# Routing one-hots, two-step layer norm, and the split of attention between loop and tail, in a fused attention and mixture-of-experts block

**Profile.** How to read it: one execution, slowest core, us unless ns; L and a number is a source line. 1 busy time by engine, 2 the same in 40 slices (tenths; PEclk the granted TensorE clock), 3 DMA queues, 4 the chain that set the end, 5 groups by cost and what they waited for, 6 DMA issues and landing times.

```text
span 152.1 us, 3194 instructions
## 1 busy us (share of the span) xinstructions
PE 135.0 (89%) x1038; PEld 118.7 (78%) x1038; DVE 91.0 (60%) x260; ACT 99.5 (65%) x251; POOL 83.8 (55%) x101
## 2 busy tenths in 40 slices
PE   7699914958999999999999899999979999979792
PEld 2498301537898889899888799988969999969681
DVE  1199499642935572856465576346277446866783
ACT  0349939927678749677675974876895978632430
POOL 7155820078787777777777676656744354731000
PEclk9955796899999999999999999999999999999999
DMA  3998815921111111211111111121101101112896
GB/s 101 317 334 379 369 58 192 347 69 52 41 51 53 52 52 47 60 48 55 49 60 41 49 39 52 34 56 34 52 17 34 41 17 34 39 39 78 274 321 175
DMA packets 10401, 16.01 MB, mean 105 GB/s; under 512 B 1969, under 2 KB 6705, under 8 KB 10257
## 3 DMA queue, kind: packets, MB, share of 16 engines
q1 hardware_dynamic: 5744, 9.64, 18.4%
q0 software_dynamic: 2240, 4.59, 10.3%
q10 hardware_dynamic: 2400, 1.57, 3.6%
HBM read 11.41 MB, written 4.39 MB: 104 GB/s over the span
## 4 chain that ended last, share of the span: by engine, by line
PE 69%; DMA 10%; ACT 6%; DVE 5%; issue 5%; SPq 1%; POOL 1%; DVEq 0%; ACTq 0%; POOLq 0%
PE bank L910 28%; PE bank L920 14%; PE bank L793 4%; PE bank L781 4%; DMA early<-y_rows 4%; PE bank L806 3%; DMA early<-in_xT 3%; PE bank L917 2%; DMA xs<-xn_rows,source 2%; PE bank L816 2%; PE bank L812 2%; PE bank L809 2%; PE bank L941 2%; DMA y_rows<-yx,dest 2%; ACT xn L414 1%
## 5 line engine op out<-in xcount | busy, mean ns | idle before, releaser
L910 PE MATMUL bank<-yx,wx 128*128 128x128 f32 x420 | 52.8, 275 | 1.0 <-ACT yx L483 0.6
L910 PEld LDWEIGHTS bank<-yx,wx 128*128 128x128 f32 x420 | 49.7, 192 | 1.4 <-issue 0.7
L357 POOL DMA_INDIRECT y_rows<-yx,dest x35 | 36.0, 1030 | 25.0 <-ACT yx L498 21.0
L351 POOL DMA_INDIRECT xs<-xn_rows,source x35 | 34.1, 974 | 20.4 <-DVE source L626 10.3
L696 DVE SCALAR_TENSOR_TENSOR silu<-silu,bank 128x384 f32<-128x384 f32 x35 | 19.4, 553 | 39.0 <-ACT silu L492 39.0
L920 PE MATMUL bank<-w2T,hT 128*128 (+1 forms) x210 | 29.7, 277 | 0.8 <-DVE hT L700 0.7
L920 PEld LDWEIGHTS bank<-w2T,hT 128*128 128x128 f32 (+1 forms) x210 | 26.2, 191 | 2.0 <-issue 1.9
L467 ACT COPY wx<-w13T 128x704 f32 x35 | 27.0, 773 | 1.0 <-issue 1.0
L492 ACT ACTIVATE silu<-bank 128x384 f32<-128x384 f32 x35 | 17.1, 490 | 10.9 <-PE bank L910 10.5
L498 ACT COPY yx<-bank 128x256 f32<-128x256 f32 (+1 forms) x35 | 12.7, 364 | 14.9 <-PE bank L920 14.8
L700 DVE TENSOR_TENSOR hT<-silu,bank 128x384 f32<-128x384 f32 x35 | 19.4, 554 | 1.2
(11 more groups left out here) (138 smaller groups left out, 196.9 us busy)
## 6 DMA issues: line engine op xcount, KB each, us to landing
w13T<-in_w13T SPq DMA_DIRECT2D x1, 2816.0 KB, 9.6
early<-y_rows SPq DMA_DIRECT2D x8, 256.0 KB, 5.3
w2T<-in_w2T SPq DMA_DIRECT2D x1, 1536.0 KB, 8.5
acc<-in_x ACTq DMA_DIRECT2D x4, 256.0 KB, 7.8
xn_rows<-xn SPq DMA_DIRECT2D x4, 256.0 KB, 2.8
out<-acc SPq DMA_DIRECT2D x8, 128.0 KB, 2.0
xs<-xn_rows,source POOLq DMA_INDIRECT x35, 2.6
y_rows<-yx,dest POOLq DMA_INDIRECT x35, 2.3
```

The source lines that it names most:

```text
L351: nc.gpsimd.indirect_dma_start(out=xs[:, j % XR, :], out_offset=None, in_=xn_rows[:, :], in_offset=bass.IndirectOffsetOnAxis(ap=source[:, ...
L357: nc.gpsimd.indirect_dma_start(out=y_rows[:, :], out_offset=bass.IndirectOffsetOnAxis(ap=dest[:, j:j + 1], axis=0), in_=yx[:, j % YR, 0:D] ...
L910: last = nc.tensor.matmul(dst[j % 2][:, cs], wx[:, j % 2, w, cs], xsT(j), start=True, stop=True)
```

**Starting point.**

| | before |
|---|---|
| median of 3 runs (lowest, highest) | 155.14 us (153.2, 156.15) |
| the profiled execution, its span | 153.88 us, 152.1 us |
| TensorE (matmul) busy | 135.0 us, 89% |
| ScalarE, VectorE, GpSimd busy | 99.5, 91.0, 83.8 us |
| TensorE's share of the chain that ended last | 69% |
| TensorE busy in 17 to 29 us, granted clock | 6.83 of 12 us, 0.84 |
| first expert matmuls begin | 34.20 us |
| TensorE busy in 37 to 60 us | 22.89 of 23 us |
| TensorE busy in 85 to 115 us | 28.30 of 30 us |
| TensorE busy in 134 to 152 us | 12.82 of 18 us |
| last result tile leaves ScalarE | 134.18 us |

**Task.**

```python
xn = layernorm(x)                                  # no gain, no bias
# attention block: normalises once more, with gain and bias
a = layernorm(xn) * ln_g + ln_b
q, k, v = split(a @ w_qkv + b_qkv)
k = k * sigmoid(a @ w_gate + b_gate)
q, k = elu(q) + 1, elu(k) + 1
num = (tril(q @ k.T)) @ v
den = sum(q * cumsum(k)) + 1e-6
attn = num / den @ w_proj + b_proj
# experts
w, idx = top_k(softmax(xn @ gate_w.T), 2); w = w / sum(w)
y = sum_k w_k * ((silu(xn @ w1[e_k].T) * (xn @ w3[e_k].T)) @ w2[e_k].T)
out = x + attn + y
```

**Change tried.**

- `count`, `hot_lo` and `hot_hi` are laid out with the pair index innermost, so that all operands of the comparisons are f16 with step 1; `count` is filled for 16 tiles by one iota.
- `hot_hi` times the token number is one VectorE multiplication instead of 16 ScalarE copies. The number is signed, negative for second choices, so one product of 39 columns replaces two for the first choices; `source` and `dest` are derived from its sign. `xn_rows` has one row more in front.
- Layer norm: GpSimd normalises groups 0 and 1 tile by tile in one instruction each instead of subtracting the mean first for all groups; ScalarE does groups 2 and 3 with a bias. `inverse_of` comes earlier, `gained(0)` ahead of `normed(2)`.
- Warm-up matmuls between the steps are (7, 2, 3, 2, 3, 4, 1) instead of (7, 2, 3, 6, 6), the last used twice.
- On TensorE group 0's projections go ahead of the one-hot products; the transposes and the gate of group 1 move out of the loop to behind them; the wait for w2 moves from ahead of the loop to the first `down`.
- 6 chunks of attention are in the loop (entries 4, 6, 8, 10, 14, 18) instead of 9, so 10 follow it, with scores two ahead.
- `diag` is made only for the 10 tiles that TensorE sums (20 instead of 32 matrices), in loop turns without other ScalarE extras; `raised` and `qk_of` are one turn later.

```diff
-WARM_UP = (7, 2, 3, 6, 6)
+WARM_UP = (7, 2, 3, 2, 3, 4, 1)
-ENTRY = {4: 0, 6: 1, 8: 2, 10: 3, 12: 4, 14: 5, 16: 6, 18: 7, 21: 8}
+ENTRY = {4: 0, 6: 1, 8: 2, 10: 3, 14: 4, 18: 5}
-IN_LOOP = 9
+IN_LOOP = 6
...
-        hot_lo = sb("hot_lo", [P, NA, P], F16)
-        hot_hi = sb("hot_hi", [P, 2, NA, NS], F16)
+        hot_lo = sb("hot_lo", [P, P, NA], F16)
+        hot_hi = sb("hot_hi", [P, 2, NS, NA], F16)
...
-        SCORE_BANK = [bank[0]] * IN_LOOP + [bank[6] if c % 2 else bank[0] for c in range(IN_LOOP, NT)]
+        SCORE_BANK = [bank[0]] * IN_LOOP + [bank[0] if c % 2 else bank[6] for c in range(IN_LOOP, NT)]
...
             def normed(g):
-                gs = slice(4 * g, 4 * g + 4)
-                pool.wait_ge(moved_set, g + 1)
+                pool.wait_ge(x_in[g], 16)
+                pool.wait_ge(minus_mean_set, g + 1)
                 pool.wait_ge(inv_set, g // 2 + 1)
-                nc.gpsimd.tensor_tensor(xn[:, gs, :], xn[:, gs, :], bcast_d(inv[:, 0, gs]), ALU.mult).then_inc(xn_set[g], 1)
+                for t in range(4 * g, 4 * g + 4):
+                    nc.gpsimd.tensor_scalar(xn[:, t, :], acc[:, t, :], minus_mean[:, t:t + 1], inv[:, 0, t:t + 1],
+                                            ALU.add, ALU.mult).then_inc(xn_set[g], 1)
...
-            def tokens_of(t):
-                nc.scalar.activation(hot_hi[:, 0, t:NA:NT, :], hot_hi[:, 1, t:NA:NT, :], ACT.Copy,
-                                     scale=token_no[:, t:t + 1]).then_inc(hot_token_set, 1)
...
-            inverse_of(1)
-            nc.vector.tensor_tensor(hot_hi[:, 1, :, :], count[:, 0:NS].unsqueeze(1).to_broadcast([P, NA, NS]),
-                                    part[:, 1, :].unsqueeze(2).to_broadcast([P, NA, NS]), ALU.is_equal).then_inc(hot_hi_set, 1)
+            nc.vector.tensor_tensor(hot_hi[:, 1, :, :].rearrange("p s (k t) -> p s k t", k=TOP_K),
+                                    count[:, 0:NS, :].unsqueeze(2).to_broadcast([P, NS, TOP_K, NT]),
+                                    part[:, 1, :].rearrange("p (k t) -> p k t", k=TOP_K).unsqueeze(1).to_broadcast([P, NS, TOP_K, NT]),
+                                    ALU.is_equal).then_inc(hot_hi_set, 1)
+            nc.vector.tensor_tensor(hot_hi[:, 0, :, :], hot_hi[:, 1, :, :], token_no[:, :].unsqueeze(1).to_broadcast([P, NS, NA]),
+                                    ALU.mult).then_inc(hot_token_set, 1)
             for k in (1, 0):
                 ks = slice(k * NT, (k + 1) * NT)
-                nc.vector.tensor_tensor(hot_lo[:, ks, :], count[:, :].unsqueeze(1).to_broadcast([P, NT, P]),
-                                        part[:, 0, ks].unsqueeze(2).to_broadcast([P, NT, P]), ALU.is_equal).then_inc(hot_lo_set, 1)
+                nc.vector.tensor_tensor(hot_lo[:, :, ks], count[:, :, :], part[:, 0, ks].unsqueeze(1).to_broadcast([P, P, NT]),
+                                        ALU.is_equal).then_inc(hot_lo_set, 1)
...
-            for k in (1, 0):
-                pe.wait_ge(hot_lo_set, TOP_K - k)
-                for t in range(NT):
-                    a = k * NT + t
-                    if k:
-                        pe.wait_ge(hot_token_set, t + 1)
-                    last = nc.tensor.matmul(INVERSE_BANK[:, 0:(1 + k) * NS].rearrange("p (w s) -> p w s", w=1 + k), hot_lo[:, a, :],
-                                            hot_hi[:, 0:1 + k, a, :], start=a == NT, stop=a == NT - 1)
-            last.then_inc(inverse_ready, 1)
-
             key_of(0)
             pe.wait_ge(wvp_set, 2)
             query_of(0)
             pe.wait_ge(route, 3)
             value_of(0)
+
+            pe.wait_ge(hot_token_set, 1)
+            for k in (1, 0):
+                pe.wait_ge(hot_lo_set, TOP_K - k)
+                for t in range(NT):
+                    a = k * NT + t
+                    last = nc.tensor.matmul(INVERSE_BANK[:, 0:NS], hot_lo[:, :, a], hot_hi[:, 0, :, a], start=a == NT, stop=a == NT - 1)
+            last.then_inc(inverse_ready, 1)
+            pe.wait_ge(xn2T_set, 1)
+            turn_xn2(1)
+            warm_up(WARM_UP[5])
+            pe.wait_ge(xn2T_set, 2)
+            pe.wait_ge(gate_set, 1)
+            gate_of(1)
+            warm_up(WARM_UP[6])
...
-                if step == 0:
+                if step == 0 and g > 1:
...
-            pe.wait_ge(w2_in, 16)
             for j in range(FULL):
...
+                    pe.wait_ge(w2_in, 16)
...
             for c in range(IN_LOOP, NT):
-                if c + 1 < NT:
-                    scores(c + 1)
                 numerator(c)
+                if c + 2 < NT:
+                    scores(c + 2)
```

More of the change, by code:

```diff
@@ L54, in build @@
     out_t = out.rearrange("a (t p) d -> p (a t) d", p=P)
-    xn_rows = nc.dram_tensor("xn_rows", [T, D], F32)
-    xn_view = xn_rows[:, :].rearrange("(p t) d -> p t d", p=P)
+    xn_rows = nc.dram_tensor("xn_rows", [1 + T, D], F32)
+    xn_view = xn_rows[1:, :].rearrange("(p t) d -> p t d", p=P)
     y_rows = nc.dram_tensor("y_rows", [YROWS + NS * P, D], F32)
@@ L77, in build @@
         tile_no = sb("tile_no", [1, NEB * EB, E])
-        count = sb("count", [P, P], F16)
-        token_no = sb("token_no", [P, NT])
+        count = sb("count", [P, P, NT], F16)
+        token_no = sb("token_no", [P, NA], F16)
         none = sb("none", [P, (NT + 1) * E], BF16)
@@ L111, in build @@
         again = sb("again", [P, NT])
+        shift = sb("shift", [P, HALF])
         warm = sb("warm", [P, 4])
@@ L139, in build @@
         part = sb("part", [P, 2, NA], F16)
-        hot_lo = sb("hot_lo", [P, NA, P], F16)
-        hot_hi = sb("hot_hi", [P, 2, NA, NS], F16)
+        hot_lo = sb("hot_lo", [P, P, NA], F16)
+        hot_hi = sb("hot_hi", [P, 2, NS, NA], F16)
         source = sb("source", [P, NS], U32)
         dest_f = sb("dest_f", [P, NS])
+        row = sb("row", [P, NS])
         dest_s = sb("dest_s", [P, NS])
@@ L175, in build @@
         logits_ready, square_set, total_set = (sem(n) for n in ("logits_ready", "square_set", "total_set"))
-        minus_mean_set, sd_set, inv_set, moved_set, again_set = (
-            sem(n) for n in ("minus_mean_set", "sd_set", "inv_set", "moved_set", "again_set"))
+        minus_mean_set, sd_set, inv_set, shift_set, again_set = (
+            sem(n) for n in ("minus_mean_set", "sd_set", "inv_set", "shift_set", "again_set"))
         xn_set = [sem(f"xn_set{g}") for g in range(NG)]
@@ L203, in build @@
         y_ready, y_set = sem("y_ready"), sem("y_set")
+        row_set = sem("row_set")
         rest_in, rest_x_ready, rest_x_set, rest_wx_set = (sem(n) for n in ("rest_in", "rest_x_ready", "rest_x_set", "rest_wx_set"))
@@ L214, in build @@
         PLACE_BANK, INVERSE_BANK, WARM_BANK, FOLD_BANK, PREP_BANK = bank[6], bank[1], bank[5], bank[7], bank[6]
-        GATE_BANK = (bank[2], PREP_BANK, PREP_BANK, PREP_BANK)
+        GATE_BANK = (bank[2], bank[2], PREP_BANK, PREP_BANK)
         K_BANK = (bank[0], PREP_BANK, PREP_BANK, PREP_BANK)
@@ L218, in build @@
         V_BANK = (bank[6], PREP_BANK, PREP_BANK, PREP_BANK)
-        TURN_BANK = (bank[4], PREP_BANK, PREP_BANK, PREP_BANK)
-        SCORE_BANK = [bank[0]] * IN_LOOP + [bank[6] if c % 2 else bank[0] for c in range(IN_LOOP, NT)]
-        NUM_BANK = [bank[7]] * (IN_LOOP // NUM) + [bank[1], bank[3], bank[7]]
+        TURN_BANK = (bank[4], bank[4], PREP_BANK, PREP_BANK)
+        SCORE_BANK = [bank[0]] * IN_LOOP + [bank[0] if c % 2 else bank[6] for c in range(IN_LOOP, NT)]
+        NUM_BANK = [bank[7]] * (IN_LOOP // NUM) + [bank[1], bank[3], bank[7], bank[1]]
         assert len(NUM_BANK) == ATTENDED
@@ L261, in experts_of @@
             return values[:n]
+        on_pe = [t for g in summed for t in range(BACK * g, BACK * (g + 1))]
+        idle = [j for j in range(3, FULL) if prep_step(j)[1] not in (0, 1, 3, 4, 7)]
+        diagonals = {j: n for n, j in enumerate((idle + [j for j in range(3, FULL) if prep_step(j)[1] in (1, 7)])[:TOP_K * len(on_pe)])}
+        assert len(diagonals) == TOP_K * len(on_pe)
         block = ctx.enter_context(nc.Block())
@@ L273, in _ @@
                 sp.dma_start(dst[:, :], src).then_inc(params_in, 16)
+            sp.dma_start(xn_rows[0:1, :], x[0, 0:1, :]).then_inc(xn_stored, 16)
             sp.wait_ge(x_in[1], 16)
@@ L276, in _ @@
             for g in range(NG):
-                sp.wait_ge(xn_set[g], 1 if g < 2 else 4)
+                sp.wait_ge(xn_set[g], 4)
                 sp.dma_start(xn_view[:, 4 * g:4 * g + 4, :], xn[:, 4 * g:4 * g + 4, :]).then_inc(xn_stored, 16)
@@ L316, in _ @@
             nc.gpsimd.memset(v1[:, :, D:D + 1], 1.0).then_inc(ones_set, 1)
-            nc.gpsimd.iota(token_no[:, :], pattern=[[1, NT]], base=1, channel_multiplier=NT,
+            nc.gpsimd.iota(token_no[:, 0:NT], pattern=[[1, NT]], base=1, channel_multiplier=NT,
                            allow_small_or_imprecise_dtypes=True).then_inc(number_set, 1)
-            nc.gpsimd.iota(spare_no[:, :], pattern=[[P, NS]], base=YROWS, channel_multiplier=1,
```

(99 more changed lines are left out.)

6 lines of the change are left out of this document (3 added, 3 removed).

**Estimate beforehand.** TensorE was taken to bound the loop, and VectorE's routing to `source`, then the first gather, the time ahead of it. 3 + 1.4 + 2.6 + 2 - 1 = 8 us off gave 147 us, range 143.5 to 151.

**After the run.** Change in run time: -3.6%.

The changed kernel takes 149.35 us (median of 10 runs, 147.81 to 151.25) against 154.68 us (153.2 to 156.15) of the kernel before in as many; the ratio is 0.9636, 95% interval 0.9581 to 0.969. It is faster by 3.6%, some 5.3 us. Medians take in every execution, and ratios leave out the few in which a kernel ran over 1.5% above its fastest. The profiled execution took 148.94 us, its span is 147.1 us, 5.0 us under that of before.

The account below looks back on a forecast made before the run.

Parts of the forecast that it names:

- The start, 3 us: Ahead of the loop: earlier `hot_hi`, products not waiting for ScalarE and faster one-hots bring the start 3 us forward.
- The step that halves the one-hots: VectorE at the start: step-1 16-bit layout should halve 1.45, 1.45 and 4.49 us, taking 3.7 us more off.
- VectorE's routing: Ahead of the loop: the chain was said to run through VectorE's routing to `source`, then the first gather.
- the new order 1 us: At the start: without the faster one-hots, `source` would still come about 1 us earlier, products no longer waiting for ScalarE.
- the row stores as the next bound: At the start: the faster one-hots gain until the row stores bound the first gather.
- Group 1's transposes and gate, 1.4 us: TensorE in the loop: transposes and gate of group 1 leave it, 0.44 and 0.93, 1.4 us.
- Three chunks out of the loop, 2.6 us: TensorE in the loop: three chunks leave it, each four pieces of 0.22 us, 2.6 us.
- the tail, 1 us: Behind the loop: the chunks come back, but scatter and read-back are the chain and TensorE has room; 1 us charged.
- ScalarE's work spread, 2 us: In the loop: spreading ScalarE's extras and dropping twelve `diag` copies gives back perhaps 2 us of TensorE's idle time.
- The feared way to the other side, at 155 us: Start and tail: slower strided one-hot products and ten chunks outlasting the read-back take back 3 us each; stalls stay.

**Why the prediction came out as it did.**

The prediction was 147 us, 8 us less than before, from four terms: 3 us at the start, 4 us for work taken out of the loop, 2 us for spread ScalarE work, and 1 us given back in the tail. The kernel took 149.35 us, 5.3 us less. The direction and the range held; two of the terms were mis-sized (the tail and ScalarE's work), and the start came to its size by another way than was argued, so that its 3 us were right is luck.

The main cause of the measured gain is that the loop starts 3.0 us earlier, at 31.21 instead of 34.20 us, and keeps that lead; it takes the faster one-hots and the rest of the new start together. With the one-hots' old layout in the changed kernel the first expert matmul fell back to 34.59 us and the kernel took 151.83 instead of 148.96 us, with loop and tail unchanged. With the new layout alone in the kernel before it came at 36.59 us and the kernel was 1.3% slower (ratio 1.0132, 1.0057 to 1.0207). Within the rest of the new start no run parted the order on TensorE from the warm-ups and the layer norm, which brings the row stores and w2's load 2.3 us forward. The second cause is the work that left the loop, 97.5 instead of 101.8 us, of which the tail took back 2.3 us.

- **The start, 3 us.** Right in size: 2.99 us. The step that halves the one-hots held: 1.45 us became 0.81 us and 4.49 us became 2.44 us. That agrees with the Trainium skill's page VectorE: DVE Perf Modes, section What auto-detection actually checks, which has the doubled rate for 16-bit tensors with step 1. Three steps of this term failed. First, it took VectorE's routing for what `source`, the table of the rows to gather, waits for, so that each microsecond off the one-hots would come off the start. In the kernel before VectorE was done at 27.45 us, but TensorE, at a gate and six warm-ups, came to the products only at 28.44 us; with the new layout alone VectorE was done at 25.8 us and `source` came 2.8 us later than before, as the products began at 29.42 us and took 2.79 instead of 1.14 us. Secondly, it gave the new order 1 us without the faster one-hots. With the old layout in the changed kernel `source` did come 1.2 us earlier than before (28.51 instead of 29.69 us), but the first expert matmul did not (34.59 us). TensorE had waited 2.01 and 1.64 us for VectorE's comparisons, its granted clock was 0.50 from the second wait on, and group 1's transposes, warm-ups and gate, which now stand ahead of the loop, took 4.9 instead of 2.8 us; 0.74 us more went in a wait for GpSimd, whose four multiplications for group 1 took 8.8 us beside VectorE's comparisons. The Trainium skill's page GPSIMD Engine Reference, section Specifications, says that GpSimd shares its SBUF interfaces with VectorE and that VectorE's instructions with two SBUF inputs contend with it; the trace agrees, with up to 3.70 us for a multiplication that takes 0.60 us otherwise. Thirdly, it named the row stores as the next bound. They had landed at 24.55 us, and the gather was issued at 27.46 us: the 32 products took 2.77 instead of 1.14 us and stood behind group 0's projections. Nor would an earlier `source` have helped: in another execution with `source` 1.05 us earlier the first gather took 4.25 instead of 2.98 us and landed 0.4 us behind w2's load, as it did in the kernel before. That the load holds the gather is read from these landings; no run moved the load.
- **Group 1's transposes and gate, 1.4 us.** Right for the loop (1.37 us when put back), but they have a second worth that was not in the sum: ahead of the loop they keep TensorE at work during the gather. With this work put back into the loop, the first twelve expert matmuls took 2.90 instead of 1.58 us at granted clock 0.50, and the kernel took 151.7 us (ratio 0.985, 0.9782 to 0.9918, where the changed kernel has 0.9636). In the kernel before group 0's projections had that place, so this is a cost avoided, not a gain over before.
- **Three chunks out of the loop, 2.6 us, and the tail, 1 us.** The last result tile came 2.75 us later with nine chunks in the loop again, as the sum had it. The tail was the step that failed: 2.3 us instead of 1 us. TensorE was busy 12.82 of 18 us there, and I took the rest for room; but the chunks stand in a row on TensorE, and in the changed kernel the chain behind the loop runs from chunk to chunk until 137.6 us and never through the read-back. From the start of the last result copy to the end it was 18.4 instead of 16.1 us; with nine chunks back in the loop it was 17.7 us in the profiled execution, 1.6 us of it because 24 summing matmuls ran at granted clock 0.50 behind a wait of 1.90 us for the read-back. So moving the chunks nets 0.3 us by the sum (2.6 less 2.3 us), or 0.5 us by that run without its loss of clock, which is an estimate. By the times it is open: 150.92 us with nine chunks (148.63 to 151.67) and 148.96 us with six, intervals of the ratios overlapping.
- **ScalarE's work spread, 2 us.** This term was mis-sized most. The loop got 4.3 us shorter, and by the two terms above 4.0 us of that is work taken out, which leaves 0.3 us; by TensorE's busy time in the loop (98.49 of 101.80 us before, 94.69 of 97.49 us after) it is 0.5 us. There were only 3.3 us of idle time in the whole loop to win. The stops were displaced, not removed: ScalarE's exponentials moved one loop turn on, `qT` on VectorE moved with them, and the value matmuls that need its bank did not. With these two steps moved back the last tile came 0.5 us earlier (kernel 148.52 us, not told apart from 148.96 us). What the fewer `diag` copies gave was not run by itself.

The feared way to the other side, at 155 us, held in its two mechanisms, slower products and ten chunks that outlast the read-back; but they cost 1.6 us and, beyond the 1 us charged, 1.3 us, not 3 us each.

**What to carry to other kernels.**

When two engines take turns on the way to a result, a faster step pays only if the next engine is free at that time: move its other work first, and see where it stands when the input comes. A slower step can cost twice, once for itself and once when the engine that waits for it comes back at the lower clock. Idle time of an engine in the tail is room only if the moved work isn't itself a chain, so lay it out in time rather than subtracting busy from span. And work that fills a wait of TensorE ahead of a dense stretch may be worth twice its length, once for itself and once for the clock behind it.

**What the runs showed of the hardware.**

- A product of 128 f16 weight columns with 39 moving ones takes 87 ns when the columns of both lie 64 bytes apart (32 in 2.77 us, granted clock 1.00). With adjacent columns it took 35 ns at granted clock 1.00 (16 in 0.56 us) and 44 ns at 0.50 (16 in 0.71 us). Which of the two operands makes the difference was not tried.
- VectorE's instructions with two SBUF inputs stretched GpSimd's 0.60 us multiplications to as much as 1.98 us (16-bit, step 1) and 3.70 us (old layout).
- After 2.57 us without a matmul the next ones ran at granted clock 0.50, and the first twelve expert matmuls took 2.90 us; with TensorE kept at work, idle for 0.96 us only, they took 1.58 us. In the tail the clock fell to 0.50 behind an idle time of 1.90 us in one run, and stayed at 1.00 behind 1.07 us in the kernel before.
- A gather issued at 26.42 us, while 1.5 MB of w2 were loading, took 4.25 us; one issued at 27.46 us took 2.98 us. Both landed 0.3 to 0.4 us behind w2. Where w2 had landed at 29.6 us, in two other runs, gathers issued at 27.5 us took 2.84 and 2.85 us.
